# Phase seams prepared one phase ahead, and the first time-mix batch made channel tile by channel tile

**Profile.** One profiled execution on the slowest core, in us unless ns is written; L12 is line 12 of the kernel. 1 busy time (PEld: TensorE's weight loads), 2 busy tenths in 40 slices (PEclk: granted clock), 3 DMA queues, 4 the chain that ended last, 5 costly groups with the idle time before them and its releaser, 6 DMA issues. The chain is left out here.

```text
span 2023.9 us, 34384 instructions
## 1 busy us (share of the span) xinstructions
PE 1851.8 (91%) x12938; PEld 1486.4 (73%) x12938; DVE 1584.7 (78%) x2713; ACT 970.2 (48%) x2376; POOL 490.5 (24%) x238
## 2 busy tenths in 40 slices
PE   9889899999986589989999999999999878999998
PEld 7657567567653388877888887788778667988997
DVE  4899999999999377657787778778878676666664
ACT  2323323323321254557777778777777732323221
POOL 0354554544545000010010011111111032333221
PEclk9989999999997899989999999999999888999999
DMA  5455555555553323310110113111112230000000
GB/s 199 111 125 137 141 137 142 140 135 133 147 126 113 121 83 112 115 59 12 43 53 33 53 48 110 48 48 48 48 59 79 84 120 22 21 22 22 22 22 21
DMA packets 65397, 167.65 MB, mean 83 GB/s; under 512 B 9552, under 2 KB 20688, under 8 KB 56400
## 3 DMA queue, kind: packets, MB, share of 16 engines
q1 hardware_dynamic: 60880, 157.06, 26.7%
q10 hardware_dynamic: 4352, 8.39, 1.2%
HBM read 140.27 MB, written 25.17 MB: 82 GB/s over the span
## 5 line engine op out<-in xcount | busy, mean ns | idle before, releaser
L707 POOL TENSOR_TENSOR tm_unit<-tm_unit,tm_kT 128x2040 f32<-128x2040 f32 x64 | 266.5, 4165 | 354.8 <-DVE tm_unit L606 215.2
L1826 ACT ACTIVATE at_prob<-at_low,at_low_min 128x256 f32<-128x256 f32 x512 | 253.6, 497 | 167.6 <-DVE at_low_min L1638 162.8
L599 DVE TENSOR_TENSOR_SCAN tm_unit<-tm_wide,tm_unit 128x512 f32<-128x512 f32 x256 | 291.7, 1201 | 0.3
L256 PE MATMUL shared_banks<-shared_lnT_hi,shared_w_hi 128*128 128x256 f32 x896 | 259.0, 289 | 5.0 <-ACTq L2363 2.7
L1630 DVE TENSOR_TENSOR at_low<-shared_banks,at_mask_neg 128x512 f32<-128x512 f32 x256 | 164.6, 685 | 125.4 <-PE shared_banks L1965 108.8
L258 PE MATMUL shared_banks<-shared_lnT_hi,shared_w_lo 128*128 128x256 f32 x896 | 254.0, 284 | 0.0
L257 PE MATMUL shared_banks<-shared_lnT_lo,shared_w_hi 128*128 128x256 f32 x896 | 254.0, 284 | 0.0
L1638 DVE CUSTOM_DVE_ANT_0 at_low<-at_low,at_mask_add 128x256 f32<-128x256 f32 x512 | 208.4, 462 | 0.0
L1762 POOL TENSOR_TENSOR at_res<-at_res,at_bo 128x1024 f32<-128x1024 f32 x16 | 39.1, 2441 | 630.4 <-DMA at_res<-x_stage 630.4
L256 PEld LDWEIGHTS shared_banks<-shared_lnT_hi,shared_w_hi 128*128 128x128 f32 x896 | 172.1, 192 | 12.9 <-issue 3.1
L257 PEld LDWEIGHTS shared_banks<-shared_lnT_lo,shared_w_hi 128*128 128x128 f32 x896 | 172.3, 192 | 1.0
(11 more groups left out here) (247 smaller groups left out, 4429.1 us busy)
## 6 DMA issues: line engine op xcount, KB each, us to landing
tm_unit<-v_rows SPq DMA_DIRECT2D x64, 1024.0 KB
at_x<-x_stage SPq DMA_DIRECT2D x16, 512.0 KB, 4.5
at_res<-x_stage SPq DMA_DIRECT2D x16, 512.0 KB
x_stage<-at_res SPq DMA_DIRECT2D x16, 512.0 KB
shared_stage<-in_w SPq DMA_DIRECT2D x12, 512.0 KB, 4.5
cm_x<-x_stage SPq DMA_DIRECT2D x9, 512.0 KB, 5.5
tm_x<-in_x SPq DMA_DIRECT2D x8, 512.0 KB, 16.1
tm_res<-in_x SPq DMA_DIRECT2D x8, 512.0 KB, 11.7
```

The lines of the kernel that those rows point to most:

```text
L256: pe.matmul(out, a[0], b[0], start=start, stop=False)
L599: r = dve.tensor_tensor_scan(buf[:, i, :], decays, buf[:, i, :], 0.0, ALU.mult, ALU.add)
L707: pool.tensor_tensor(buf[:, :, 1:L], buf[:, :, 1:L], kT[par][:, c, 1:L].unsqueeze(1).broadcast_to([P, UW, L - 1]), ALU.mult)\
L1826: r = act.activation(prob[h % LIVE][:, t, :], low[h % LIVE][:, t, :], ACT.Exp, bias=low_min[h % LIVE][:, t:t + 1], scale=-1.0, accum_out=r ...
```

**Old kernel.**

- time, median of 3 (lowest to highest): 2033.02 us (2028.38 to 2036.36)
- the profiled execution: its time / its span: 2025.65 us / 2023.9 us
- busy: PE / DVE / ACT / POOL: 91% / 78% / 48% / 24%
- mean granted TensorE clock: 0.965 of full speed
- first scan of the time mix starts: 60.81 us
- channel mix: first instruction / first product: 691.63 us / 709.85 us
- MLP: its first matmul: 1636.67 us

**Reference program.**

```python
xa = ln(x); sx = shifted(xa) - xa
t = tanh((xa + sx * maa_x) @ maa_w1)              # five small mixes
xw, xk, xv, xr, xg = [xa + sx * (maa_j + t_j @ maa_w2_j) for j in "wkvrg"]
w = exp(-exp(time_decay + tanh(xw @ decay_w1) @ decay_w2))
r, k, v, g = xr @ Wr.T, xk @ Wk.T, xv @ Wv.T, silu(xg @ Wg.T)
# per head, over l:  out = r . (faaaa * k v^T + s);  s = k v^T + w * s
x = x + (groupnorm(out) * g) @ Wo.T               # time mix
xc = ln(x); sxc = shifted(xc) - xc
rr = sigmoid((xc + sxc * fmaa_r) @ fWr.T)
kk = square(relu((xc + sxc * fmaa_k) @ fWk.T))
x = x + rr * (kk @ fWv.T)                         # channel mix
x = x + self_attention(ln(x)) @ w_ao
x = x + cross_attention(ln(x), ctx) @ w_co
x = x + gelu(ln(x) @ w1 + b1) @ w2                # MLP
```

**Modification.** In the time mix, the first norm no longer waits for the mix weights, warm-up matmuls are fewer, and the first batch is projected tile by tile of 128 channels (v, k, decay and r interleaved, each copied out by itself); the mixes r and g change buffers, and g's is made behind the first scan. Its last batch also loads and splits the channel mix's weights fWk and fWr (the low parts at the end on DVE) and norms and transposes the channel mix's batch 0. The channel mix starts with the shift of that batch. The end of the attentions makes the GELU of the first hidden group and splits the first quarter of w2; the last quarter of w1 is loaded there. New holders place these tiles so that they live across the phases.

```diff
-WARM = 22
+WARM = 13
...
+class Bridge:
+    def __init__(self, ctx, nc):
+        def sb(name, shape):
+            return ctx.enter_context(nc.sbuf_tensor(f"bridge_{name}", shape, F32, side="right"))
+        def twice(name, shape, later_shape):
+            with nc.sbuf_tensor(f"bridge_{name}_part", later_shape, F32R, side="right") as part:
+                pass
+            return sb(name, shape), part
+        self.w, parts = zip(*[twice(f"w{i}", [P, CT, C], [P, CT, C]) for i in range(3)])
+        self.mixed, self.wr_lo = zip(*[twice(f"mixed{i}", [P, CT, L], [P, CT // 2, C]) for i in range(2)])
+        self.wk, self.wr_hi = parts[:2], parts[2]
+        self.kT = sb("kT", [P, CT, L + 1])
+        self.fixed = sb("fixed", [P, 2, P])
+        self.vecs = sb("vecs", [P, len(CHAN_VECS), CT])
+        self.prev = sb("prev", [P, B, CT])
...
+class Tail:
+    def __init__(self, ctx, nc):
+        def sb(name, dtype=F32R):
+            return ctx.enter_context(nc.sbuf_tensor(f"tail_{name}", [P, CT, L], dtype, side="right"))
+        self.qT = [sb(f"qT_{part}") for part in ("hi", "lo")]
+        self.kT = [sb(f"kT_{part}") for part in ("hi", "lo")]
+        self.src = sb("src", F32)
+        self.src_parts = [sb(f"src_{part}") for part in ("hi", "lo")]
+        self.w2 = [[a[:, :, :].rearrange("p (a b) l -> p a (b l)", a=2) for a in (self.qT[part], self.kT[part])]
+                   for part in range(2)]
...
+        next_in = sem("next_in", 0)
+        next_chunks = [(weights["fWk"][:, c:c + 2, :], bridge.wk[0][:, c:c + 2, :], bridge.wk[1][:, c:c + 2, :], C) for c in (0, 2)]
+        next_chunks += [(weights["fWr"][:, c:c + 2, :], bridge.wr_hi[:, c:c + 2, :], bridge.wr_lo[c // 2][:, :, :], C) for c in (0, 2)]
+        stages = [t[:, :, :].rearrange("p a b -> p (a b)") for t in (shift, rkf, x[1], mixed[2])]
+        split = SplitWeights(ctx, nc, "tm", sem, next_chunks, 4, stages)
...
-            loads = [(vecs, "time_vecs"), (fixed, "fixed"), (prev, "prev1"), (w_mix1, "maa_w1"), (w_mix2, "maa_w2")]
-            for tile, name in loads:
+            for tile, name in [(vecs, "time_vecs"), (fixed, "fixed"), (prev, "prev1")]:
                 sp.dma_start(tile[:, :, :], weights[name]).then_inc(first_in.sem, 16)
+            for tile, name in [(w_mix1, "maa_w1"), (w_mix2, "maa_w2")]:
+                sp.dma_start(tile[:, :, :], weights[name]).then_inc(mix_in.sem, 16)
...
+                if not next_batch:
+                    load_next(0, mix_scaled)
+                    load_next(1, now_ps)
+                    load_next(2, ln.normed_done)
+                    load_next(3, proj_ps)
...
+            def first_mix(j, slot):
+                dve.wait_ge(mix_ps.sem, mix_ps.at(0, j + 1))
+                if j == 3:
+                    dve.wait_ge(dec_hidden.sem, dec_hidden.all(0))
+                dve.tensor_tensor(slot[:, :, :], ps_mix[:, :, :], shift[:, :, :], ALU.mult).then_inc(mix_scaled.sem, 1)
+                if j >= 3:
+                    dve.wait_ge(mix_scaled.sem, mix_scaled.at(0, j + 1))
+                    dve.tensor_tensor(slot[:, :, :], slot[:, :, :], xa[:, :, 1:L + 1], ALU.add).then_inc(mix_added.sem, 1)
...
+                norm_input(0)
                 scale_weights()
-                norm_input(0)
                 shifts(0)
                 centre_wv()
                 centre_s0(0, 0)
...
                 add(0, 0)
                 mix(0, 1)
                 add(0, 1)
+                first_mix(2, mixed[2])
                 ln.vector_moments(dve, 1, 1, with_eps=False)
-                for j in range(2, 5):
-                    mix(0, j)
-                    add(0, j)
                 norm_input(1)
+                first_mix(3, mixed[2])
...
                 for u in range(UNITS):
                     unit_scan(n, u)
                     if not prev_batch:
+                        if u == 0:
+                            first_mix(4, yg)
+                            unit_read(n, par, 0)
                         if u == 1:
-                            rkf_part(n, par)
+                            first_rkf_part(0)
                     if next_batch:
...
+                        if u == 1:
+                            ln.vector_moments(dve, B, 0, with_eps=False)
+                        if u == 4:
+                            norm_input(B)
...
+                if n == 0:
+                    pool.wait_ge(first_out.sem, first_of_k[c])
...
             def finish(n):
+                for i in range(4):
+                    split.vector_lo(dve, i)
                 norm_rstd(n)
...
+            def next_turned_out(part):
+                act.wait_ge(next_in.sem, 32)
+                act.wait_ge(kv_done.sem, kv_done.all(B - 2))
+                act.wait_ge(rkf_done.sem, rkf_done.all(B - 2))
+                ln.scalar_out(act, B, part, before=None if part else (bridge.kT, bridge.prev, 0),
+                              scale=bridge.vecs[:, 0, :], shift=bridge.vecs[:, 1, :],
+                              out=lambda c: bridge.kT[:, c, 1:L + 1])
+            def next_weights(chunks):
+                act.wait_ge(proj_ps.sem, proj_ps.all(B - 1))
+                for i in chunks:
+                    split.scalar_hi(act, i)
...
-                first_v(0)
-                k_out(0, 0)
+                v, k, r = vT[:, :, 1:L + 1], kT[0][:, :, 1:L + 1], rT[0]
+                first_copy(v[:, 0, :], proj_0, FIRST_V0)
+                first_copy(v[:, 1, :], y_0, FIRST_V1)
+                first_copy(k[:, 0, :], proj_2, FIRST_K0)
+                ln.scalar_std(act, 1, eps[:, 0:1])
                 decay_tanh(0)
-                decay(0, 0)
+                first_copy(v[:, 2, :], y_2, FIRST_V2)
+                first_decay()
                 widen(0, 0, 0)
-                ln.scalar_std(act, 1, eps[:, 0:1])
+                first_copy(r[:, 0, :], y_0, FIRST_R0)
+                first_copy(k[:, 1, :], y_2, FIRST_K1)
+                first_copy(r[:, 1, :], proj_0, FIRST_R1)
+                first_copy(v[:, 3, :], y_0, FIRST_V3)
                 ln.scalar_normalise(act, 1, 1)
-                r_out(0, 0)
-                for part in range(2):
-                    turned_out(1, part)
+                first_copy(k[:, 2, :], y_2, FIRST_K2)
+                turned_out(1, 0)
+                first_copy(k[:, 3, :], proj_2, FIRST_K3)
+                first_copy(r[:, 2, :], y_0, FIRST_R2)
+                turned_out(1, 1)
+                act.wait_ge(proj_ps.sem, proj_ps.at(0, R))
+                act.activation(r[:, 3, :], proj_0, ACT.Copy).then_inc(proj_out.sem, 4)
...
                     ln.scalar_std(act, n + 2, eps[:, 0:1])
+                if not next_batch:
+                    ln.scalar_std(act, B, eps[:, 0:1])
                 g_out(n, par)
+                if not next_batch:
+                    next_weights((0, 1))
                 if prev_batch:
...
+            def first_tile(f, m, slot, out, free):
+                if free:
+                    pe.wait_ge(first_out.sem, free)
+                for c in range(CT):
+                    r = pe.matmul(out, w_proj[f][:, c, m * P:(m + 1) * P], mixed[slot][:, c, :],
+                                  start=c == 0, stop=c == CT - 1)
+                return r
...
+                pe.wait_ge(mix_added.sem, mix_added.at(0, ADDED[0]))
+                first_tile("v", 0, 0, proj_0, 0).then_inc(first_ps.sem, 1)
                 mixer(0, 2)
+                first_tile("v", 1, 0, y_0, 0).then_inc(first_ps.sem, 1)
                 pe.wait_ge(proj_in.sem, 16 * 4)
-                project(0, 1, "k")
+                pe.wait_ge(mix_added.sem, mix_added.at(0, ADDED[1]))
+                first_tile("k", 0, 1, proj_2, 0).then_inc(first_ps.sem, 1)
+                first_decay_hidden()
                 mixer(0, 3)
-                decay_hidden(0)
-                decay_out(0)
+                first_tile("v", 2, 0, y_2, 0).then_inc(first_ps.sem, 1)
+                pe.wait_ge(first_out.sem, FIRST_K0)
+                decay_out(0, first_ps)
                 mixer(0, 4)
-                project(0, 3, "r")
-                for part in range(2):
-                    ln.tensor_turn(pe, 1, part)
+                pe.wait_ge(mix_added.sem, mix_added.at(0, ADDED[3]))
+                first_tile("r", 0, 2, y_0, FIRST_V1).then_inc(first_ps.sem, 1)
+                first_tile("k", 1, 1, y_2, FIRST_V2).then_inc(first_ps.sem, 1)
+                first_tile("r", 1, 2, proj_0, FIRST_W).then_inc(first_ps.sem, 1)
+                first_tile("v", 3, 0, y_0, FIRST_R0).then_inc(first_ps.sem, 1)
+                first_tile("k", 2, 1, y_2, FIRST_K1).then_inc(first_ps.sem, 1)
+                ln.tensor_turn(pe, 1, 0)
+                first_tile("k", 3, 1, proj_2, FIRST_W).then_inc(first_ps.sem, 1)
+                first_tile("r", 2, 2, y_0, FIRST_V3).then_inc(first_ps.sem, 1)
+                ln.tensor_turn(pe, 1, 1)
+                first_tile("r", 3, 2, proj_0, FIRST_R1).then_inc(proj_ps.sem, 4)
...
```

(147 more changed lines are left out.)

229 lines of the change are left out of this document (135 added, 94 removed).

**Forecast.** The prediction took idle time at three places in series as the bound: 8 + 11 + 14 = 33 us, of which it took 29 because slower unit loads may return some, giving 2004 us, range 1991 to 2017.

**Effect.** Faster: a run takes 0.62% less time than it did.

The changed kernel took 2020.1 us (median of 20 runs, 2012.22 to 2035.1), the kernel before 2031.45 us beside it (20 runs). The ratio is 0.9938, 95% interval 0.9922 to 0.9953: faster by 0.6%, 11.4 us by the medians where 29 were forecast. The profiled execution has a span of 2011.8 us, 12.1 under 2023.9.

A forecast was written before the change was run, and what follows sets the result against it.

The forecast's parts named there:

- Two seams in series, so time taken out there leaves the whole: Time mix to channel mix, and attentions to MLP: idle time there, in series with all behind it, shortens the whole.
- Net about 11 us: Entering the channel mix: 12.5 us moves into the last time-mix batch, moved norm costs DVE about 2 us; net 11 us.
- the first seam: Time mix to channel mix: load, norm, transposes and output move out, 12.5 us; shift to product, 5.7 us, stays.
- its way to the slow side: Last time-mix batch: weight loads and ACT splits delay units and decays, time mix ends 20 us later; about 2045 us, slower 0.03.
- The start: about 8 us: First time-mix batch: DVE's first scan could begin near 52.5 us instead of 60.81 us, saving about 8 us.
- 14 us: Attentions to MLP: TensorE waits of 9.3 and 6.7 us go, less about 2 us for GELU on DVE.
- the second seam: Attentions to MLP: TensorE waits 9.3 us for low weights and 6.7 us for the hidden group's low part.

**Why the prediction was wrong.**

Main cause of the outcome: the change won some 26 us behind the time mix and gave 15 of them back in the time mix's last batch, because it put 2 MB of the channel mix's weights into the load queue ahead of the last two v units, and their splits on ACT ahead of the group norm. From its first scan of that batch to its last read (the multiply by r), DVE stood idle for 0.4 us before the change and for 17.4 and 19.5 us in two executions after it. With ACT's splits moved behind the decays it still stood idle for 10.1 and 8.9 us, almost all of it for late units; with the loads moved behind the last unit as well, and the splits behind the norm's output, for 0.25 us. These are the windows views (stretch, its length, busy time of PE, PE's loads, DVE, ACT and POOL, granted clock, DMA share, GB/s) of the kernel before, the changed kernel, the one with the splits moved and the one with both moved:

```profile
600.12:661.98 61.86, 35.42 (x220) 18.73 (x212) 61.47 (x46) 12.57 (x19) 32.69 (x14) 0.78 0.39 110
```

```profile
599.46:676.34 76.88, 38.15 (x228) 20.68 (x220) 59.49 (x53) 19.52 (x30) 28.11 (x14) 0.69 0.47 112
```

```profile
602.94:678.07 75.13, 39.26 (x226) 21.15 (x219) 65.03 (x53) 19.21 (x30) 31.12 (x14) 0.70 0.51 119
```

```profile
604.55:669.86 65.31, 38.53 (x228) 20.66 (x220) 65.06 (x53) 19.16 (x30) 29.59 (x14) 0.69 0.53 135
```

With both moved, the last batch and the time mix's end took 95.0 us instead of 106.5 and 109.5 (91.5 before the change), and the ratio to the kernel before went from 0.9949 (0.9921 to 0.9977) to 0.9884 (0.984 to 0.9929), measured side by side. The two intervals touch, but all four times with both moved (2001.85 to 2010.54 us) lie below all ten of the changed kernel beside it (2012.46 to 2028.46).

- "Two seams in series, so time taken out there leaves the whole": right. Entry of the channel mix to its first product fell from 18.22 to 6.92 us, and the MLP took 14.65 us less. The forecast had 12.5 us moved out and 16 us of waits going.
- "Net about 11 us" for the first seam: this step failed, in its term for what the move costs. It priced DVE's norm at 2 us and the low parts at nothing. Both sizes were right: the norm's own DVE instructions took 1.8 us in the changed kernel, and from the last read to the channel mix it took 29.65 us with the low parts and 29.65 without them, so they did sit in DVE's idle time. The loads and ACT's order were left at no cost in the sum. They made up the idle time above, the stretch grew by 15 us, and the seam alone came out 3.7 us slower. With both moved 11.6 to 14.5 us came back; the 3.5 us that stayed are DVE's busy time, 65.1 us instead of 61.5, the norm included. The prediction had named loads and splits, as its way to the slow side, priced there with 20 us, but counted them as unlikely. The last batch before the change showed the risk already: POOL waited for units there (6.73 us at the longest), with DMA engines 51% busy from 620 to 639 us.
- ACT's order and the traffic go back to the same loads, and the one hid the other. With ACT's splits moved and the loads left in place, DVE's gap of 17.14 us went, and 3.90 and 5.81 us of waits for late units came; two executions of that order took 106.05 and 98.32 us for the stretch, and its timed ratios, 0.9900 and 0.9927, are not clearly better than the changed kernel's. How much is ACT's place without the traffic was not tried: with the loads behind the last unit and ACT in its old place, that unit's buffer would wait for ACT and ACT for the loads. So how the 11.6 to 14.5 us divide between the two is not shown.
- "The start: about 8 us": the first scan came 11.35 us earlier, more than forecast, since the v unit landed earlier too (POOL started at 44.73 instead of 47.75 us). But the second batch started only 2.85 us earlier, and in the four other traces with this start between 2.90 earlier and 1.52 later. The mis-sized step was to take the scan for the end of the start. The g mix was moved behind it, not removed, and the second batch's norm output waits for that mix, so that batch's first mixed input came only 4.1 us earlier (74.25 instead of 78.34 us). Right behind it DVE stood 4.43 us for the third batch's x, where it had not stood before. With that x loaded earlier this wait went, the waits for mixers grew, and the second batch started at 139.83 us, no earlier than in the changed kernel (139.88).
- "14 us" for the second seam, 16 us of waits less 2 us for the GELU: the MLP took 14.65 us less, but not by that sum, and so near by luck. The 16 us of waits went, yet others came, the longest 4.7 us for the third hidden group; over the whole MLP TensorE's idle time fell by 10.1 us, from 22.4 to 12.3. The other 4.6 us came from the same 2264 matmuls being busy for less time, 361.0 instead of 365.6 us, at a granted clock of 0.99 instead of 0.97 of full speed; up to 1700 us it averaged 0.92 instead of 0.81. The prediction had no term for this. What its GELU costs the end of the attentions was put at 2 us; channel mix and attentions together took 8.4 to 11.8 us less over five traces, against 11.3 us from the first product alone, which leaves room for about that much.
- The sum, then, by the profiled pair: 2.85 - 2.19 - 15.02 + 11.81 + 14.65 = 12.1 us, against 8 + 11 + 14. The 2.19 is within the swing of the middle batches.

The MLP's two windows, before and after:

```profile
1635.95:2023.90 387.95, 365.58 (x2264) 327.58 (x2264) 257.01 (x235) 110.46 (x197) 112.00 (x47) 0.97 0.10 34
```

```profile
1638.50:2011.80 373.30, 361.02 (x2264) 324.81 (x2264) 247.87 (x228) 107.95 (x194) 108.45 (x46) 0.99 0.09 33
```

**What to carry to other kernels.**

Work moved into the phase ahead is free only on engines and queues that have room at that moment: for each moved load ask what is issued behind it and who waits for that, and for each moved instruction what stands behind it in that engine's order. Put prefetches behind the last load that the running phase needs, and their first use behind everything on the path. And where a wait is taken out in the middle of a pipeline, follow the next batch's landmarks: an earlier first scan that leaves the second batch where it was has won little.

**What the hardware showed.**

The first 512 KB load of the moved weights took 18 us from its issue to its use (issued at 619.46, taken at 637.89 us), while the DMA engines were busy at 85% and moved 172 GB/s. This is the windows view of the changed kernel; columns are the stretch, its length, busy time of PE, PE's loads, DVE, ACT and POOL, granted clock, DMA share, GB/s:

```profile
619.00:638.00 19.00, 1.91 (x18) 0.51 (x16) 7.10 (x7) 2.74 (x4) 3.95 (x2) 0.58 0.85 172
```

The Trainium skill, page "DMA: Bandwidth & Descriptors", section "Queues, rings and completion order", says that each DMA engine takes the descriptors of one ring in order. The traces agree in part. With ACT's splits moved and the loads left in place, the unit issued behind the weights was taken by POOL 29.3 us after its issue (626.93 to 656.24 us); with the weights issued last the same unit took 18.6 us (628.76 to 647.34). But the unit issued 0.7 us ahead of the weights was late as well, 19.5 us against 13.9, and ring order alone does not say why; that stays open.

The granted clock in that stretch averaged 0.58 of full speed, near the lower of its two levels (1.2 of 2.4 GHz), while PE was busy for 1.91 of 19 us.

A DVE instruction on 128x2 elements with both inputs in SBUF took 4.24 us before the change, while POOL worked from 56.37 to 60.88 us; without POOL beside it the same line took 0.16 us. It is the line ahead of the first scan, so that part of the 8 us at the start was such a stand. The Trainium skill, page "SBUF — State Buffer", section "SBUF: two separate sides", describes an exclusive port pair shared by VectorE and GpSimd; these rows of the kernel before agree (timeline of DVE, then of POOL):

```profile
11.69 0.16 DVE L180 SCALAR_TENSOR_TENSOR tm_ln_offset<-tm_ln_moments,tm_ln_rstd 128x2 f32<-128x2 f32 x1
...
56.65 4.24 DVE L180 SCALAR_TENSOR_TENSOR tm_ln_offset<-tm_ln_moments,tm_ln_rstd 128x2 f32<-128x2 f32 x1
```

```profile
56.37 4.51 POOL L707 TENSOR_TENSOR tm_unit<-tm_unit,tm_kT 128x2040 f32<-128x2040 f32 x1 [2.97 <-DMA tm_unit<-v_rows]
```
